# Order of the first loads and of GpSimd's first work at the begin of an attention stage

## The edit

KC is loaded ahead of the values and constants for quad 0, and ahead of the maxima's rows for quad 1, where it waits for the second of the five counted steps of the difference before instead of for its end. On GpSimd KC is cleared ahead of `ones`, and yn and the ones in V are cleared behind quad 0's first difference.

```diff
             def load_kc(quad):
-                sp.wait_ge(differed, quad) if quad else sp.wait_ge(kc_made, 1)
+                sp.wait_ge(apart_steps, 5 * quad - 3) if quad else sp.wait_ge(kc_made, 1)
...
             sp.wait_ge(w["v_stored"], 16 + 16 * QB * NCH)
+            sp.wait_ge(ones_made, 1)
+            load_kc(0)
+            place_ones(0)
             load_v(0)
-            sp.wait_ge(ones_made, 1)
-            place_ones(0)
-            load_kc(0)
             load_qk(sp, scr, 1, Q[1], K[1], qk_loaded[1])
             for s in range(1, SLOTS):
                 place_ones(s)
+            load_kc(1)
             load_m(0, 0, 0)
-            load_kc(1)
...
+            pool.memset(KC[:, :, :], 0.0).then_inc(kc_made, 1)
             pool.memset(ones[:, :], SHIFT).then_inc(ones_made, 1)
-            pool.memset(KC[:, :, :], 0.0).then_inc(kc_made, 1)
...
-            pool.memset(yn[:, :, :], 0.0).then_inc(yn_cleared, 1)
+            difference_of_keys(0, 0, 16 * LOADS)
             for s in range(VSLOTS):
                 pool.memset(V[s][:, :, :, DH:2 * DH], 1.0)
-            difference_of_keys(0, 0, 16 * LOADS)
             place_v(0, 0)
             difference_of_keys(1, 1, 16 * LOADS)
+            pool.memset(yn[:, :, :], 0.0).then_inc(yn_cleared, 1)
             quads(body)
```

## What the kernel has to compute

```python
xn = layernorm(x)
q_lat, k_lat, v_lat = xn @ Wq_down, xn @ Wk_down, xn @ Wv_down   # (b, t, 16, 64)
q = concat(q_lat @ Wq_up_c, rope(q_lat @ Wq_up_e))               # (b, 16, t, 16)
k = concat(k_lat @ Wk_up_c, rope(k_lat @ Wk_up_e))
v = v_lat @ Wv_up
att = softmax(causal(q @ k.T / sqrt(16)))
attn = (att @ v).transpose().reshape(b, t, 256) @ Wc
h = gelu(xn @ ternary(W_fc).T)
ffn = layernorm(h) * ln_w + ln_b
return x + attn + ffn @ ternary(W_proj).T
```

## Where the time went without the edit

| What | Value |
|---|---|
| Median of 3 runs | 1917.17 us (1913.06 to 1918.38) |
| The profiled execution's own time | 1912.73 us |
| Its span in the profile | 1910.9 us |
| Busy share: TensorE, VectorE, ScalarE, GpSimd | 96%, 88%, 83%, 28% |
| PEclk in slices 10 to 14 of 40 (from 0) | 8, 5, 9, 9, 9 tenths |
| Chain that ended last | PE 45%, ACT 14%, issue 7%, DVE 5%, POOL 1%, SPq 1% |

### Its profile

One profiled execution on the slowest core, in us unless ns is written; L12 is line 12 of the kernel. 1 busy time (PEld: TensorE's weight loads), 2 busy tenths in 40 slices (PEclk: granted clock), 3 DMA queues, 4 the chain that ended last, 5 costly groups with the idle time before them and its releaser, 6 DMA issues.

```text
span 1910.9 us, 41847 instructions
## 1 busy us (share of the span) xinstructions
PE 1832.3 (96%) x13879; PEld 695.6 (36%) x13879; DVE 1678.8 (88%) x4770; ACT 1582.8 (83%) x1916; POOL 538.3 (28%) x648
## 2 busy tenths in 40 slices
PE   6899999999879999999999999999999999999998
PEld 6555555565412222222332323222232322323223
DVE  5699999999779898999999999999999999999961
ACT  2477667666339999999999999999999999999994
POOL 0122112112151342415234241432414144241210
PEclk7899999999859999999999999999999999999999
DMA  4133333325333133140414314142341415323112
GB/s 177 32 95 104 88 88 102 106 75 117 102 80 66 22 58 49 31 64 22 81 35 80 58 44 64 44 95 30 72 59 43 67 40 94 43 59 64 35 40 74
DMA packets 160324, 129.01 MB, mean 68 GB/s; under 512 B 95344, under 2 KB 144752, under 8 KB 159768
## 3 DMA queue, kind: packets, MB, share of 16 engines
q1 hardware_dynamic: 160152, 126.88, 30.7%
HBM read 74.60 MB, written 42.98 MB: 62 GB/s over the span
## 4 chain that ended last, share of the span: by engine, by line
PE 45%; ACT 14%; issue 7%; DVE 5%; POOL 1%; SPq 1%; DMA 0%; DVEq 0%; ACTq 0%; POOLq 0%
PE pv L1570 18%; ACT prob L1352 12%; PE st L1555 10%; PE sm L1532 10%; PE sm L1503 4%; PE st L1542 2%; DVE sm L1433 2%; ACT excess L1345 1%; DVE sm L1421 1%; DVE pm L1438 1%; DVE pm L1421 0%; DVE pm L1433 0%; PE sm L1527 0%; ACT Y L1335 0%; POOL apart L1262 0%
## 5 line engine op out<-in xcount | busy, mean ns | idle before, releaser
L1352 ACT ACTIVATE prob<-st 128x1024 f32<-128x1024 f32 x1088 | 1047.7, 1029 | 62.7 <-PE st L1555 53.5
L1570 PE MATMUL pv<-prob,V 128*32 128x512 f32 (+3 forms) x5120 | 589.6, 542 | 5.6 <-POOL prob L1311 5.3
L1421 DVE CUSTOM_DVE_ANT_0 sm<-sm,mask 128x256 f32<-128x256 f32 (+3 forms) x1024 | 473.9, 521 | 39.2 <-PE sm L1532 35.0
L1532 PE MATMUL sm<-K,Q 48*128 48x512 f16 (+3 forms) x2112 | 479.8, 350 | 16.5 <-DVE pm L1421 6.9
L1555 PE MATMUL st<-Q,K 50*128 50x512 f16 (+3 forms) x2560 | 476.9, 353 | 13.9 <-ACT prob L1352 8.3
L1438 DVE TENSOR_REDUCE pm<-sm 128x1 f32<-128x512 f32 x640 | 412.6, 684 | 40.3 <-PE sm L1532 37.0
L1311 POOL TENSOR_SCALAR_AFFINE_SELECT prob<-prob 128x256 f32<-128x256 f32 (+1 forms) x448 | 190.4, 439 | 862.5 <-ACT prob L1352 857.7
L1433 DVE CUSTOM_DVE_ANT_0 sm<-sm,excess 128x512 f32<-128x512 f32 x448 | 301.3, 711 | 16.8 <-PE sm L1532 16.0
L1532 PEld LDWEIGHTS sm<-K,Q 48*128 48x128 f16 x2112 | 151.4, 95 | 325.6 <-DVE pm L1433 109.2
L1555 PEld LDWEIGHTS st<-Q,K 50*128 50x128 f16 x2560 | 125.2, 94 | 370.3 <-ACT prob L1352 270.4
L1345 ACT ACTIVATE excess<-st 128x1024 f32<-128x1024 f32 x218 | 220.6, 1025 | 9.1 <-DVE pm L1438 4.7
(11 more groups left out here) (169 smaller groups left out, 1938.1 us busy)
## 6 DMA issues: line engine op xcount, KB each, us to landing
Q<-scratch_q SPq DMA_DIRECT2D x102, 128.0 KB, 4.2
K<-scratch_k SPq DMA_DIRECT2D x102, 128.0 KB, 7.0
x<-in_x SPq DMA_DIRECT2D x16, 512.0 KB, 4.4
scratch_v<-Rt SPq DMA_DIRECT2D x64, 128.0 KB, 2.0
scratch_r<-Rt SPq DMA_DIRECT2D x16, 512.0 KB, 3.2
V_raw<-scratch_v SPq DMA_DIRECT2D x16, 512.0 KB, 10.0
Yc<-Y SPq DMA_DIRECT2D x124, 64.0 KB
spread<-scratch_i SPq DMA_DIRECT2D x124, 64.0 KB, 2.2
```

The source lines that it names most:

```text
L1352: act.activation(prob_of(quad, k)[:, :, :], st[number % ST][:, :, :], ACT.Exp).then_inc(exp_done, 1)
L1421: i = dve.tensor_tensor_reduce(x, x, mask[:, CH - block_width(t, k):], 1.0, -3e38, ALU.add, ALU.max, best(h, t, k))
L1532: i = pe.matmul(dst[:, at:at + width], lhsT=Q[slot][r, h // 2, t * P:(t + 1) * P], rhs=K[slot][r, h // 2, k * CH:k * CH + width], start=Tr ...
L1570: i = pe.matmul(pv[2 * DH * h:2 * DH * (h + 1), CH - width:CH], lhsT=V[quad % VSLOTS][:, j, h, :], rhs=prob_of(quad, u)[:, h % 2, at:at + ...
```

## A guess before measuring

The prediction took a chain through loads and GpSimd, with TensorE waiting, to bound the kernel. It summed 1917.2 - 5.3 + 1.8 = 1913.7 us, between 1908 and 1918.5 us.

## Timing with the edit

The edit hardly moved the run time (-0.33%).

| | before | after |
|---|---|---|
| Median | 1915.8 us (1910.44 to 1920.77, 22 runs) | 1908.17 us (1905.25 to 1913.98, 22 runs) |
| Ratio after to before | | 0.9967, 95% interval 0.9958 to 0.9976 |
| The profiled execution | 1912.73 us, span 1910.9 us | 1908.34 us, span 1906.5 us |
| Clearing of the mask, the start of attention | 516.02 us | 520.18 us |
| PEclk in slices 10 to 14 of 40 | 8, 5, 9, 9, 9 | 9, 5, 9, 9, 9 |

The ratio is 6.3 us of 1915.8 us, with an interval of 4.6 to 8.0 us. The means of the runs lie 6.3 us apart too, the two medians 7.6 us.

The account below looks back on a forecast made before the run.

Parts of the forecast that it names:

- TensorE's second wait: TensorE waiting for the first masked probabilities, until 569.51 us; all 5.30 us were to go.
- The first difference comes 1.8 us later: Start of attention: constants copied behind the first load of swapped keys, so TensorE's first wait grows by 1.8 us.
- GpSimd's clearing costs nothing where it is put: Tile clearing moved behind the first difference on GpSimd: no cost, as GpSimd waited anyway.
- The sum, 3.5 us: Whole kernel: 5.3 us gained less 1.8 us lost, from 1917.2 to 1913.7 us.
- the named risk: TensorE's half-speed clock might rise 12 us later without the stall, losing 6 us, for 1920 us; slower had chance 0.10.
- The range and the chances: Whole kernel: between 1908 and 1918.5 us; faster by over 0.3% 0.32, within 0.3% 0.58, slower 0.10.

Follow-up runs that it names:

- the second trace of the changed kernel: The changed kernel again with no edit, timed beside the kernel before: 1909.99 us median (12 runs), ratio 0.9976 (0.9961 to 0.9991).

## Review

### Why the prediction was right, and what its size missed

The main cause of the gain is the second load of swapped keys. Before, it was issued behind the rows of maxima; GpSimd's second difference of keys waited for it, GpSimd's first masks stood behind that difference, and TensorE waited 5.30 us for the masks. With this load alone moved ahead, the wait was gone, the first weighted sums came 5.2 us sooner, and the kernel measured 0.9957 of before (0.9942 to 0.9972), 8.2 us less (5.4 to 11.1). With everything else of the change and this load put back, the wait was 5.84 us and the ratio 1.0009 (0.9998 to 1.002).

The forecast in points:

- *The 5.30 us of TensorE's second wait go whole: right.* The forecast had GpSimd through with the second difference and the last clearing at 557 to 559 us, which is 41 to 43 us behind the clearing of the mask. It was through at 40.7 us (560.92 us, with the mask cleared at 520.18 us), and then waited 3.85 us for ScalarE's first probabilities. On the way the second load was issued 24.5 and 25.7 us behind the clearing in the two traces of the changed kernel, where 23.5 us was forecast, and in the second of them GpSimd waited 1.09 us for it, where none was forecast; the slack took that in.
- *The first difference comes 1.8 us later, as the constants it needs are copied behind the first load: right.* TensorE's first product with it moved from 22.7 to 24.5 us behind the clearing, and with the constants copied ahead of the first load again, as before, it was at 22.6 us. As forecast nothing hid this: of the 5.3 us a third was given back. GpSimd started 1.8 us after the issue of the last small copy had ended (529.67 to 531.51 us), and 1.9 us before the change, so the load put ahead moved the start by the full 2.89 us of its issue. The first difference lost only 1.8 us of that, as its second step no longer waits for the swapped keys (1.10 us before).
- *GpSimd's clearing costs nothing where it is put: right,* within 0.3 us. It costs 0.5 us only with the second load put back, where yn's clearing falls between the late difference and the masks.
- *The sum, 3.5 us: mis-sized.* The first sums came 3.6 us sooner, but the measured gain is 6.3 us (4.6 to 8.0) in one comparison and 4.6 us (1.7 to 7.5) in the other. The forecast lies in the second interval and below the first. The term it left out is TensorE's clock at the begin, which it knew only as a risk of loss (a rise 12 us later, 1920 us). The clock rose from 0.50 to 1.00 at 51.5 and 53 us in the two traces of the changed kernel, and at 57, 57 and 59.5 us in the three of before. In the first pair the lead had grown from 3.6 us at the first sums to 4.55 us at the sums 59.0 us after the clearing of the mask (63.6 us before). With later falls of the clock taken out, the mean lead of all traces is 3.9 us some 450 us on, and 3.7 us at the end. So the clock at the begin gave at most some 0.9 us, an estimate, with the sign opposite to the named risk.
- *What stays open is up to some 2.5 us between the 3.9 us and the measured 6.3 and 4.6 us.* It isn't a place in the new order: the two traces of the changed kernel reach their first sums within 0.01 us of each other, and the order behind them adds nothing, as the lead of 3.7 us at the end of the span shows. The later falls of the clock cost one trace of the changed kernel nothing and the other 11.0 us, and those of before 3.4, 5.1 and 8.6 us, which is too much scatter for five traces. The mean granted clock of an execution says more where it is on record: it was 0.9751 over 34 executions of the changed kernel and 0.9736 over 54 of the kernel before, which of some 1910 us is 3.0 us less lost to the slow clock, with 1.7 us to either side. (These are in part from different comparisons; within the second, 12 executions against 30, it is 1.2 us with 2.7 us to either side.) The earlier rise at the begin makes up 2.8 us of that by itself (5.6 us earlier by the means of the traces, at half speed). That leaves 0.2 us for rarer falls, with the same 1.7 us to either side. The stages ahead of attention differ as well: the mask was cleared between 516.0 and 520.2 us in the eight traces, by stages that the change doesn't touch. So the rest has no cause shown.
- *The range and the chances.* The measured 1908.17 us lies only 0.2 us inside the lower end of the forecast 1908 to 1918.5 us, so that it fell inside is in part luck. A change within 0.3% was called likeliest, with faster by over 0.3% second. The gain came out at 0.33% in the first comparison and at 0.24% in the second, on either side of that bound. Of the 5.5 us between the predicted 1913.7 us and the measured 1908.17 us, 1.4 us is that the kernel before measured 1915.8 us in more runs instead of the 1917.17 us that the sum started from.

The Trainium skill says in "TensorE: Matmul & The Clock Gate", section "Part 1: The HAM clock gate", that the slow level is the default and activity releases it. The rows agree in direction: in all eight traces the clock rose to 1.00 only after TensorE had come to its weighted sums. Without a stall ahead of them that was 1.6 and 3.1 us after the first sums in the two traces of the changed kernel, 2.3 us with the second load moved alone, and 4.5 us with the constants copied ahead of the first load again. With the stall it was 3.5, 3.4 and 5.9 us in the three of before and 4.2 us with the second load put back. The two groups overlap, so that the stall itself held the clock back beyond the later start of the sums isn't shown.

### What to carry to other kernels

When an engine's order holds work for later turns ahead of work that is wanted now, look what that later work waits for: here one load, issued 12.5 us sooner, took a stall of 5.3 us from TensorE, which no busy share showed. When two loads feed one operation and the second step alone needs one of them, issue first what the first step needs; here the other order cost 1.8 us of the gain. To compare traces, count from a common event of the stage that was changed, and take out what the clock did, before a difference of a few microseconds is given a cause.

### What the runs showed of the hardware

TensorE's granted clock fell to 0.50 for some microseconds in a stage in which TensorE is busy for 96 to 99% of the time. In the rows of the second trace of the changed kernel TensorE was busy for 3.21 of 4 us while ScalarE was busy for all 4.00 us (828 to 832 us), and the clock was 0.57 in the next 4 us. In the trace of before it was 3.22 us against 4.00 us, and the clock then 0.64 (744 to 752 us). The same stretches passed without a fall in other traces of the same kernel, so that the same program lost from 0 to 11.0 us in 450 us. The Trainium skill describes a clock that goes to and fro in "TensorE: Matmul & The Clock Gate", section "A second HAM failure mode: psum-queue depth-cycling", for a kernel in which TensorE idles briefly and often between groups of matmuls. The rows agree in that TensorE had idled for 0.8 of 4 us ahead of both falls; what starts a fall they don't show. A microsecond of full clock lost in this way cost about a microsecond of time: between the two traces of the changed kernel 11.0 us more of it stand beside 11.7 us more of time (519.0 against 507.3 us).
